# Head mixes of a fused four-layer graph network in three PSUM banks instead of two

## The edit

The mix of head 2 is written to bank_d0 and that of head 3 to bank_c0, so that bank_c1 holds head 1 alone. The waits follow: c_mix 2 waits for the last use of bank_d0 by the unit before (o_made), c_mix 3 for head 0 to have left bank_c0, c_project 0 for all four heads and c_project 1 for head 1, d_project 0 for head 2 to have left bank_d0. The exponentials of heads 2 and 3 wait until their staging buffer has been read. The orders of the turn on the engines are changed with it, most of it for the middle units.

```diff
+        mix_banks = (bank_c0, bank_c1, bank_d0, bank_c0)
...
 def c_project(s, k):
-                        pe.wait_ge(h_made, s.before * H - 1 + k)
+                        pe.wait_ge(h_made, s.before * H - 2 * k)
...
 def c_mix(s, h):
                 if h < 2:
                     pe.wait_ge(kept3, s.n * G)
-                else:
-                    pe.wait_ge(h_made, s.n * H - (H + 1 - h))
+                elif h == 3:
+                    pe.wait_ge(h_made, s.n * H - (H - 1))
+                elif s.again:
+                    pe.wait_ge(o_made, s.before)
-                        last = product((bank_c0, bank_c1)[h % 2][:, k * P:(k + 1) * P],
+                        last = product(mix_banks[h][:, k * P:(k + 1) * P],
...
 def d_project(s, b):
                 if b == 0:
-                    if s.again:
-                        pe.wait_ge(o_made, s.before)
+                    pe.wait_ge(h_made, s.n * H - 1)
...
 def c_elu_exp(s, h):
+                if h >= 2:
+                    act.wait_ge(h_made, s.n * H - (H + 1 - h))
```

The order of the middle units on GpSimd, from the start of a turn (in brackets the lag of the unit):

```diff
-shift norm4 (7), d_relu_low (6), c_elu_less 2 (5), c_elu_less 3 (5), c_head_low 1, 2, 3 (5), norm1 (3), norm3 (6),
-a_gate (2), b_low (3), b_bias (3), a_low (1), c_bias (4), ..., c_elu_less 0, 1 (4), c_head_low 0 (4)
+d_relu_low (6), c_elu_less 2, 3 (5), c_head_low 0 (5), shift norm4 (7), c_head_low 1, 2, 3 (5), norm1 (3), norm3 (6),
+a_low (1), a_gate (2), b_low (3), c_bias (4), b_bias (3), ..., c_elu_less 0, 1 (4)
```

On TensorE, for the middle units (steps that keep their place left out):

```diff
-c_scores 1, b_convolve 0, c_project 3 | c_mix 0, c_mix 1, b_scores | c_mix 3, c_transpose, b_turn | a_turn, d_project 0
+b_convolve 0, c_scores 1, c_project 3 | c_mix 0, b_scores, c_mix 1 | c_transpose, c_mix 3, b_turn | d_project 0, a_turn
```

On ScalarE, for the middle units:

```diff
-c_elu_exp 0, lean att1, c_elu_exp 1 | c_high, c_elu_exp 2, c_elu_exp 3 | c_keep 0, c_head_high 3, a_high
+c_elu_exp 0, c_elu_exp 1, lean att1 | c_elu_exp 2, c_high, c_elu_exp 3 | c_keep 0, a_high, c_head_high 3
```

More of the change, by code:

```diff
@@ L567, in turn @@
                 u.early(5, c_head_low, 1)
-                u.main(7, shift, norm4)
-                u.main(6, d_relu_low)
+                u.main(5, c_elu_less, 2)
+                u.main(5, c_elu_less, 3)
+                u.main(5, c_head_low, 0)
                 u.early(5, c_head_low, 2)
@@ L572, in turn @@
                 u.late(5, c_elu_less, 2)
-                u.main(5, c_elu_less, 2)
                 u.late(5, c_elu_less, 3)
-                u.main(5, c_elu_less, 3)
                 u.late(5, c_head_low, 1)
-                u.main(5, c_head_low, 1)
+                u.main(7, shift, norm4)
                 u.early(3, variance_eps, norm1)
                 u.early(3, rstd, norm1)
-                u.main(5, c_head_low, 2)
                 u.early(2, a_gate)
                 u.at(4, low_out, 1)
-                u.main(5, c_head_low, 3)
                 u.late(5, c_head_low, 2)
+                u.main(5, c_head_low, 1)
+                u.main(5, c_head_low, 2)
                 u.late(5, c_head_low, 3)
                 u.at(3, low_ff, 0)
-                u.main(3, variance_eps, norm1)
                 u.early(7, shift, norm4)
-                u.main(3, rstd, norm1)
-                u.main(6, variance_eps, norm3)
                 u.late(6, variance_eps, norm3)
-                u.main(2, a_gate)
+                u.main(5, c_head_low, 3)
                 u.late(3, variance_eps, norm1)
                 u.late(3, rstd, norm1)
+                u.main(3, variance_eps, norm1)
+                u.main(3, rstd, norm1)
                 u.late(6, rstd, norm3)
+                u.main(6, variance_eps, norm3)
                 u.main(6, rstd, norm3)
@@ L599, in turn @@
                 u.early(6, rstd, norm3)
+                u.main(1, a_low)
+                u.main(2, a_gate)
                 u.late(2, a_gate)
-                u.at(3, b_low)
-                u.main(3, b_bias)
+                u.late(3, b_low)
+                u.early(3, b_low)
                 u.early(1, a_low)
                 u.early(3, b_bias)
-                u.main(1, a_low)
                 u.late(3, b_bias)
-                u.main(4, c_bias)
                 u.late(4, c_bias)
                 u.late(1, a_low)
+                u.main(3, b_low)
                 u.early(2, variance_eps, norm0)
+                u.main(4, c_bias)
+                u.main(3, b_bias)
+                u.early(2, rstd, norm0)
+                u.late(2, variance_eps, norm0)
                 u.main(2, variance_eps, norm0)
-                u.early(2, rstd, norm0)
                 u.main(2, rstd, norm0)
-                u.late(2, variance_eps, norm0)
                 u.late(6, variance_eps, norm4)
@@ L620, in turn @@
                 u.at(3, low_out, 0)
+                u.at(3, low_head_columns)
+                u.main(4, c_normalise, 0)
+                u.late(5, d_normalise)
                 u.main(5, d_normalise)
-                u.main(4, c_normalise, 0)
-                u.at(3, low_head_columns)
-                u.late(5, d_normalise)
+                u.main(4, c_normalise, 1)
                 u.late(4, c_normalise, 0)
                 u.at(4, low_out_columns)
-                u.main(4, c_normalise, 1)
                 u.at(2, low_l2)
                 u.at(2, low_heads, 1)
+                u.main(6, variance_eps, norm4)
                 u.early(4, c_bias)
@@ L637, in turn @@
                 u.late(5, d_elu_less)
-                u.main(6, variance_eps, norm4)
-                u.early(3, rstd, norm2)
                 u.main(3, variance_eps, norm2)
-                u.late(3, rstd, norm2)
-                u.main(3, rstd, norm2)
+                u.at(3, rstd, norm2)
+                u.main(6, rstd, norm4)
                 u.at(5, d_output_low)
-                u.late(4, c_elu_less, 0)
-                u.early(4, c_elu_less, 0)
+                u.at(4, c_elu_less, 0)
+                u.main(4, c_elu_less, 1)
                 u.late(6, shift, norm4)
@@ L930, in turn @@
             def turn(u):
-                u.late(6, d_scores)
                 u.main(5, c_scores, 1)
-                u.main(4, b_convolve, 0)
-                u.early(4, b_convolve, 1)
                 u.main(5, c_project, 3)
                 u.main(4, b_convolve, 1)
+                u.late(6, d_scores)
+                u.early(4, b_convolve, 1)
                 u.late(4, b_convolve, 1)
@@ L943, in turn @@
                 u.at(4, b_conv_project, 0)
+                u.late(4, b_conv_project, 1)
                 u.main(4, b_conv_project, 1)
-                u.late(4, b_conv_project, 1)
                 u.at(3, spread_head, 1)
                 u.early(4, b_conv_project, 1)
+                u.main(5, c_project, 5)
                 u.late(6, d_turn)
-                u.at(5, c_project, 5)
+                u.early(5, c_project, 5)
+                u.late(5, c_project, 5)
                 u.main(6, d_turn)
@@ L952, in turn @@
                 u.early(6, d_turn)
+                u.main(3, b_transpose)
                 u.early(3, b_transpose)
-                u.main(3, b_transpose)
                 u.early(5, c_turn, 0)
                 u.late(3, b_transpose)
+                u.late(5, c_turn, 0)
                 u.main(5, c_turn, 0)
-                u.late(5, c_turn, 0)
                 u.early(6, d_mix)
+                u.main(6, d_mix)
                 u.early(5, c_turn, 1)
                 u.at(3, spread_head, 2)
-                u.main(6, d_mix)
                 u.main(5, c_turn, 1)
@@ L972, in turn @@
                 u.at(3, spread_head, 3)
+                u.main(5, c_mix, 1)
                 u.late(5, c_mix, 1)
@@ L979, in turn @@
                 u.late(2, a_scores)
+                u.late(6, d_ff1)
+                u.late(5, c_mix, 2)
                 u.main(5, c_mix, 2)
-                u.late(6, d_ff1)
+                u.late(4, c_transpose)
                 u.main(2, a_scores)
-                u.main(5, c_mix, 3)
-                u.late(5, c_mix, 2)
-                u.late(4, c_transpose)
                 u.early(5, c_mix, 2)
                 u.main(4, c_transpose)
+                u.main(5, c_mix, 3)
                 u.early(4, c_transpose)
@@ L995, in turn @@
                 u.early(6, d_ff2)
-                u.late(3, b_mix)
-                u.early(3, b_mix)
+                u.at(3, b_mix)
                 u.at(0, spread_head, 0)
-                u.main(3, b_mix)
                 u.main(4, c_project, 0)
                 u.late(4, c_project, 0)
+                u.main(4, c_project, 1)
                 u.late(2, a_turn)
                 u.early(4, c_project, 0)
-                u.at(4, c_project, 1)
-                u.main(4, c_scores, 0)
-                u.late(4, c_scores, 0)
+                u.late(4, c_project, 1)
+                u.early(4, c_project, 1)
+                u.at(4, c_scores, 0)
+                u.late(5, d_project, 0)
+                u.early(5, d_project, 0)
+                u.at(3, spread_out)
+                u.main(5, d_project, 0)
                 u.main(2, a_turn)
```

(132 more changed lines are left out.)

60 lines of the change are left out of this document (24 added, 36 removed).

## What the kernel has to compute

```python
x = _layernorm(x + L0_gnn(x, adj, ...))      # stage a: one attention
x = _layernorm(x + L1_gnn(x, adj, ...))      # stage b: one attention, 128 columns, and the projection
x = _layernorm(x + L2_gnn(x, adj, ...))      # stage b: graph convolution
x = _layernorm(x + L3_gnn(x, adj, ...))      # stages c and d

def _gat_heads(x, adj, W, a):
    Wh = einsum('bnf,hfo->bhno', x, W)
    f1, f2 = einsum('bhno,ho->bhn', Wh, a[:, :O]), einsum('bhno,ho->bhn', Wh, a[:, O:])
    e = f1[:, :, :, None] + f2[:, :, None, :]
    e = where(e > 0, e, 0.01 * e); e = where(adj > 0, e, -1e9)
    return einsum('bhnm,bhmo->bhno', softmax(e), Wh)          # the mix
h = elu(_gat_heads(x, adj, W_heads, a_heads))                 # 4 heads of 256
out = elu(_gat_heads(h, adj, W_out[None], a_out[None])[:, 0]) # 1024 -> 256
y = relu(out @ w1 + b1) @ w2 + b2 + out
```

## Baseline

| | |
|---|---|
| time, median of 3 runs (lowest, highest) | 1087.31 us (1086.74, 1087.65) |
| the profiled execution, its span | 1087.44 us, 1085.6 us |
| TensorE matmuls busy | 1030.3 us, 95% |
| TensorE weight loads busy | 992.2 us, 91% |
| ScalarE busy | 845.5 us, 78% |
| VectorE busy | 761.3 us, 70% |
| GpSimd busy | 749.7 us, 69% |
| chain that ended last, by engine | PE 65%, POOL 13%, ACT 12%, issue 5%, DVE 5% |

### Its profile

One profiled execution on the slowest core, in us unless ns is written; L12 is line 12 of the kernel. 1 busy time (PEld: TensorE's weight loads), 2 busy tenths in 40 slices (PEclk: granted clock), 3 DMA queues, 4 the chain that ended last, 5 costly groups with the idle time before them and its releaser, 6 DMA issues.

```text
span 1085.6 us, 24279 instructions
## 1 busy us (share of the span) xinstructions
PE 1030.3 (95%) x7950; PEld 992.2 (91%) x7950; DVE 761.3 (70%) x3193; ACT 845.5 (78%) x2540; POOL 749.7 (69%) x1011
## 2 busy tenths in 40 slices
PE   6889999999999999999999999999999999999963
PEld 3679999999999999999999999999999999999862
DVE  4586777777777777777777777778777677777531
ACT  3377888888888888888887888888888888887751
POOL 4356778776777776767778676777777777677652
PEclk9999999999999999999999999999999999999995
DMA  6000000000011101110100011101100001000000
GB/s 199 20 21 21 21 30 28 14 21 30 30 31 30 30 2 31 30 31 30 30 30 15 18 30 30 31 30 31 30 2 30 31 30 30 21 11 11 11 11 19
DMA packets 39553, 30.79 MB, mean 28 GB/s; under 512 B 2434, under 2 KB 39426, under 8 KB 39427
## 3 DMA queue, kind: packets, MB, share of 16 engines
q1 hardware_dynamic: 39136, 29.11, 8.7%
q10 hardware_dynamic: 292, 0.15, 0.1%
HBM read 20.86 MB, written 8.39 MB: 27 GB/s over the span
## 4 chain that ended last, share of the span: by engine, by line
PE 65%; POOL 13%; ACT 12%; issue 5%; DVE 5%; ACTq 0%; DVEq 0%; POOLq 0%
PE bank_c L682 17%; PE bank_d L885 17%; PE bank_a L682 14%; PE bank_b L682 6%; POOL relu_l L506 3%; PE bank_d L682 3%; POOL p L484 3%; PE bank_c L840 3%; ACT relu_s L1172 2%; ACT z L1126 2%; DVE x L1429 2%; ACT relu_h L1178 2%; ACT att_p L1048 1%; POOL norm_rstd L429 1%; PE bank_a L926 1%
## 5 line engine op out<-in xcount | busy, mean ns | idle before, releaser
L490 POOL TENSOR_TENSOR h_l<-h_s,h_h 128x512 fp32r<-128x512 f32 x128 | 163.0, 1288 | 19.4 <-ACT h_h L1152 15.6
L682 PE MATMUL bank_c<-p_t,proj 128*128 128x128 f32 x1024 | 133.3, 278 | 2.3 <-ACT p_t L1140 1.6
L1120 ACT COPY proj<-bank_c 128x344 f32<-128x344 f32 x192 | 86.3, 449 | 55.6 <-PE bank_c L682 53.5
L682 PEld LDWEIGHTS bank_c<-p_t,proj 128*128 128x128 f32 x1024 | 121.9, 191 | 4.1 <-ACT p_t L1140 2.0
L1544 DVE SCALAR_TENSOR_TENSOR h_s<-elu,bank_c 128x512 f32<-128x512 f32 x128 | 85.3, 685 | 48.8 <-POOL elu L511 48.7
L429 POOL TENSOR_TENSOR norm_rstd<-norm_var_eps,half_c 128x2 f32<-128x2 f32 x160 | 110.9, 694 | 7.6
L885 PE MATMUL bank_d<-wo_h,h_l 128*128 128x258 f32 x512 | 106.4, 289 | 0.3 <-POOL h_l L490 0.3
L682 PE MATMUL bank_c<-wh_h,xt_l 128*128 128x344 f32 x384 | 103.7, 351 | 0.3 <-ACT proj L1120 0.3
L885 PE MATMUL bank_d<-wo_h,h_h 128*128 128x258 f32 x512 | 103.1, 283 | 0.0
L885 PE MATMUL bank_d<-wo_l,h_h 128*128 128x258 f32 x512 | 102.7, 282 | 0.0
L1134 ACT ACTIVATE p<-z,neg_max 128x128 f32<-128x128 f32 x256 | 99.9, 403 | 0.0
(11 more groups left out here) (187 smaller groups left out, 3332.7 us busy)
## 6 DMA issues: line engine op xcount, KB each, us to landing
xt_s<-x_t_in_dram SPq DMA_DIRECT2D x64, 128.0 KB, 2.7
x<-x_in_dram SPq DMA_DIRECT2D x32, 256.0 KB, 2.8
out_dram<-result SPq DMA_DIRECT2D x32, 256.0 KB, 3.1
wh_stage<-wh_in_dram SPq DMA_DIRECT2D x4, 256.0 KB, 4.9
h_s<-wo_in_dram SPq DMA_DIRECT2D x1, 1024.0 KB, 7.9
p<-w_t_in_dram SPq DMA_DIRECT2D x1, 512.0 KB, 4.7
p_t<-ff_in_dram SPq DMA_DIRECT2D x2, 256.0 KB, 4.7
w_s<-w_in_dram SPq DMA_DIRECT2D x1, 256.0 KB, 2.8
```

Of the source, the lines that this page charges most:

```text
L490: pool.tensor_tensor(h_l[:, h, :, :, :], h_s[:, h, :, :, :], h_h[:, h, :, :, :].bitcast(F32), ALU.subtract).then_inc(h_lo, 1)
L682: last = nc.tensor.matmul(dst, left, right, start=(k == 0), stop=(k == len(pairs) - 1 and not open_end))
L1120: nc.scalar.copy(proj3[:, b, third * FILL:(third + 1) * FILL], (bank_c1 if k else bank_c0)[:, 0:FILL]).then_inc(head_proj_kept, 1)
```

## A guess before measuring

TensorE was taken to set the time; -0.15 + 0.25 + 0.1 = +0.2 us a turn over 24 units gave about +5 us, fill and drain unchanged. It predicted 1091 us, between 1083 and 1099.

## Measured

Run time stayed within half a per cent, up by 0.31%.

The kernel after took 1089.97 us (median of 20 runs, 1089.19 to 1092.81), the kernel before 1087.32 us in as many runs beside it (1086.31 to 1088.49): ratio 1.0031, 95% interval 1.0024 to 1.0038. The medians lie 2.65 us apart; the ratio amounts to 3.4 us, since seven of the 20 runs after are longer than the rest (1091.68 to 1092.81, the other thirteen 1089.19 to 1090.31).

What follows compares the result with a forecast made beforehand.

Steps and rivals of the forecast that it cites:

- TensorE bounds the middle, and three banks loosen nothing: Middle turns: TensorE, busy 247.67 of 250 us, sets the time; the third bank only loosens waits that cost nothing.
- A gain of 0.1 to 0.2 us at the second feed-forward product: Second feed-forward product's wait for relu_l: head 0's low part now stands behind relu_l on GpSimd, gaining 0.1 to 0.2 us a turn.
- The next unit's projection waits 0.25 us for head 3: c_project 0 of the next unit waits for head 3's h_s, as head 3 sits in bank_c0: about 0.25 us a turn.
- The low parts of the heads come 0.1 to 0.3 us late: d_project 0: four low parts on GpSimd end at 620.3 us, delaying head 3's first product 0.1 to 0.3 us a turn.
- The other side: Feed-forward chain shortens by 0.3 us, early elu chain hides both new waits: about 1081 us; faster by over 0.2%: chance 0.24.

## Afterwards

### Why the total came near and the terms of the sum did not

**The main cause.** A turn of the pipeline, in which one unit of two graphs enters and one leaves, takes 31.35 us in the middle of the kernel before. The kernel became 0.31% slower chiefly because VectorE forms conv_l, the low part of the graph convolution's input, too late in each middle turn: TensorE is busy 99% of the time there, and its first convolution product now waits for it. The change moved steps on VectorE as well. With the statistics of the last norm placed behind the first layer's residual sum, and a small step of the head scores (c_neg 1) ahead, conv_l ends 0.06 us before its product starts instead of 0.73 us. That costs 0.11 us in each of 20 turns, 2.3 us; one turn of before had 0.25 us of its own that is gone after, so 2.0 us remain. Moving the step that forms conv_l back up brought the turn from 31.47 to 31.35 us; the two moves made in the kernel before raised it to 31.50 us. The rest that is accounted for, 1.1 us, is the projection of the next unit waiting for head 3 to leave its bank: 0.2 us in each of three turns of the fill, 0.3 us in one turn of the drain and 0.05 us in two. With both undone and every other moved step kept, the kernel took 1086.68 us against 1086.50 us, so the two together are the cost. How it divides between them is read from the traces. The whole times do not show the division: with conv_l alone moved back the ratio was 1.0024, with the old banks alone 1.0041, and both intervals overlap that of the change, 1.0024 to 1.0038.

**TensorE bounds the middle, and three banks loosen nothing.** Right. The new orders with the two old banks had a turn of 31.45 us, against 31.47 us with three; the three banks in the old orders made it 31.77 us.

**A gain of 0.1 to 0.2 us at the second feed-forward product.** Wrong. The forecast had the low part of head 0 out of the way of relu_l on GpSimd. The wait for relu_l is 6.3 us in 21 turns, where it was 6.1. GpSimd had not been in the way: in either kernel it starts relu_l 0.08 us after relu_h is ready. The chain of two ScalarE steps and one on GpSimd takes 2.84 us in both (610.30 to 613.14, and 612.23 to 615.07), and ScalarE starts it 0.03 to 0.04 us after the first feed-forward product ends in both, so there was nothing to tighten.

**The next unit's projection waits 0.25 us for head 3.** Right as a mechanism, and wrong for the middle turns. With the three banks in the old orders it waits 0.4 us a turn, and the kernel took 1097.33 us (1.0104). In the changed order h_s of head 3 ends 2.12 us after the second feed-forward product's first weight load, where it was 2.59 us, and the projection starts at 2.29 us as ever. The forecast had the exponential of head 2 go ahead of xt_h (the rounded input of the next projections) and credited it 0.05 us; the new order gave 0.5 us. By the timelines, ScalarE starts its run of the two exponentials and xt_h 0.87 us before that product instead of 0.51 us, and ends the exponential of head 3 0.4 us earlier; the -1 on GpSimd and h_s on VectorE follow. No run moved that step alone. The early and late units kept their old order, and there the wait stands, where the forecast took the fill and the drain as unchanged.

**The low parts of the heads come 0.1 to 0.3 us late.** Wrong. They end at 621.73 us and the product of head 3 is due at 622.08. The sequence on GpSimd was read rightly, four steps and a short one, but it began and ended earlier than was taken: counted from the feed-forward product it ends at 6.54 us, and the forecast had it at 7.05. About 0.3 us of that is the same early elu chain that was missed in the point above; the five steps took 5.2 us where the forecast counted 5.4.

**The other side.** The forecast named a way in which the early elu chain has head 3 ready in time, so that neither bank wait shows. That came true in the middle turns; the gain of 0.3 us that was to come with it did not.

**What was not looked at.** No term of the sum was on VectorE, which was busy 70% and had idle time before many of its steps. The slack of 0.73 us before the convolution product stood in the trace of before, and the diff put about 0.75 us of statistics and 0.3 us of c_neg 1 ahead of that step.

**The size.** The terms were -0.15 +0.25 +0.1 = +0.2 us a turn over 24 turns, which is +4.8 us; the time that was named, 1091 us, is 3.7 us above before, and nothing accounts for the difference. None of the three terms showed in the middle turns. What cost 0.11 us a turn there was a wait that the sum did not have, and the rest lay in the fill and the drain. The measured 2.65 us (medians) or 3.4 us (ratio) came near the forecast by luck.

### What to carry to other kernels

When the engine that sets the time is 99% busy, a reordering can gain little and lose at any place where a side engine's result arrives with a few tenths to spare: list these margins from the timeline first (here 0.73 us for conv_l) and lay every moved step against them, also the steps that have nothing to do with the purpose of the change. When turns repeat, align both traces at one instruction and compare offsets; that finds a 0.1 us loss at once, where the busy shares and the list of waits show nothing. An adapted order protects only the turns that it was written for: the early and late ones pay the raw price of a changed dependency.

### What the runs showed of the hardware

A wait of TensorE of 0.1 us is not listed as a wait here. It sits in the duration of the first matmul behind it, and in the later start of the weight load (16.11 us into the turn instead of 15.98). The convolution's matmuls between 250 and 900 us (duration in ns, min/median/max) in before and in after:
```profile
L682 PE MATMUL bank_a<-w_h,conv_l x168: 277/280/285, 252.9 to 882.0; 128*128 128x256 f32 x168
```
```profile
L681 PE MATMUL bank_a<-w_h,conv_l x168: 277/281/380, 253.7 to 884.8; 128*128 128x256 f32 x168
```
The medians agree, and only the longest tells: 380 ns against 285. Where the wait for conv_l was longer, it is listed, as 0.25, 0.17, 0.35 and 0.21 us in the last turns of the kernel that had the two VectorE moves alone. And the kernel with 0.1 us more in every turn shows the same busy share (247.59 against 247.67 of 250 us).

TensorE's granted clock is 1.00, the level of 2.4 GHz, through the whole middle. In the drain it goes to 0.50, the level of 1.2 GHz, in six of the eight traces, those of after and of its five variants: for some 3.5 us in the variants and 6.5 us in after. It falls around a gap of 2.42 us in which TensorE has nothing to do, and comes back while TensorE is at work. It lengthened that turn by 1.1 to 2.2 us. In both traces of the kernel before the same gap of 2.42 us passed at full clock. The Trainium skill, in "TensorE: Matmul & The Clock Gate", section "What's actually happening", says that the clock follows how busy the engine has been recently and that the same kernel comes out differently from run to run with the phase of the hardware's own count. The traces agree with the first in the dips around gaps. They agree with the second in the fill: from 20 to 36 us one trace of the kernel before has 1.00 and the other 0.50, with the same work and the same whole time (1087.44 and 1087.45 us). Whether it is the phase that decides in the drain was not isolated. The kernel with both causes undone had the dip and the time of before, so in the medians it is not the cause. How much of the scatter of after's run times it makes is open, as only one of them has a trace; the mean granted clock of each run does not sort them (0.971 to 0.987 in the seven runs above 1091 us, 0.973 to 0.989 in the others).
